# A ViT block with routed experts: scatters of dispatched rows in bursts of three

## What was changed

Within each of the four runs, GpSimd waits before the fourth and the seventh scatter until all earlier ones of the run have landed. It also waits for the landing of all of run 0 before it begins run 1. The number, the order and the content of the scatters stay the same.

```diff
+        BURST = 3
...
             def dispatch(r):
                 c, lo, hi = RUNS[r]
                 for k in range(lo, hi):
+                    if k > lo and (k - lo) % BURST == 0:
+                        pool.wait_ge(s_scat[r], 16 * (k - lo))
                     PO.indirect_dma_start(dbuf[:, :], bass.IndirectOffsetOnAxis(ap=pos[:, c, k:k + 1], axis=0),
                                           h1[:, k, :], None).then_inc(s_scat[r], 16)
...
             dispatch(0)
+            pool.wait_ge(s_scat[0], 16 * (RUNS[0][2] - RUNS[0][1]))
             dispatch(1)
             second_choice(0)
             dispatch(2)
```

## The program it belongs to

```python
scores = jnp.sqrt(jax.nn.softplus(flat @ gate_w))
_, indices = jax.lax.top_k(scores + gate_bias, 2)
weights = jnp.take_along_axis(scores, indices, axis=1)
weights = weights / jnp.clip(weights.sum(axis=-1, keepdims=True), 1e-06)
combine = combine.at[jnp.arange(N)[:, None], indices].add(weights)
y = _expert(flat, w1s, w2s, w3s)                  # shared expert
# for each expert e:  silu(min(x @ w1, 10)) * clip(x @ w3, -10, 10) @ w2
routed = jnp.einsum('etd,te->td', out_e, combine)
h = _layernorm(h + y + routed)
```

## The kernel as it stood

| | |
|---|---|
| median of 3 runs | 658.39 us (655.45 to 661.45) |
| profiled execution | 656.61 us, span 654.8 us |
| mean granted TensorE clock | 0.952 |
| PE busy | 581.6 us (89%) |
| DVE busy | 452.8 us (69%) |
| ACT busy | 353.0 us (54%) |
| POOL busy | 179.4 us (27%) |
| chain that ended last, by engine | PE 70%, DVE 9%, POOL 8%, issue 7% |
| chain that ended last, POOL dbuf L1522 | 6% |
| L1522, the scatters, x36 | 39.4 us busy, mean 1095 ns, first start 277.6, last 327.7 us |

### One profiled run, no edit

One profiled execution on the slowest core, in us unless ns is written; L12 is line 12 of the kernel. 1 busy time (PEld: TensorE's weight loads), 2 busy tenths in 40 slices (PEclk: granted clock), 3 DMA queues, 4 the chain that ended last, 5 costly groups with the idle time before them and its releaser, 6 DMA issues.

```text
span 654.8 us, 15546 instructions
## 1 busy us (share of the span) xinstructions
PE 581.6 (89%) x4574; PEld 450.8 (69%) x4575; DVE 452.8 (69%) x1064; ACT 353.0 (54%) x644; POOL 179.4 (27%) x207
## 2 busy tenths in 40 slices
PE   8899989899898769887769999999999999999971
PEld 6777878778787655565547767777777777777751
DVE  0366978879788767879726766666566667666885
ACT  2777687776877606553324455455445444554434
POOL 3002414224143232178700122122112212221312
PEclk9999999899999558989969999999999999999996
DMA  8333546265442414222211111111111111111703
GB/s 326 130 97 141 170 123 174 81 185 163 128 144 76 131 57 114 68 84 80 76 41 28 43 42 31 40 42 42 28 42 42 41 30 42 42 32 39 239 1 108
DMA packets 56825, 57.99 MB, mean 89 GB/s; under 512 B 22832, under 2 KB 52800, under 8 KB 55648
## 3 DMA queue, kind: packets, MB, share of 16 engines
q1 hardware_dynamic: 52896, 49.63, 26.1%
q0 software_dynamic: 3904, 8.06, 3.6%
HBM read 41.83 MB, written 15.83 MB: 88 GB/s over the span
## 4 chain that ended last, share of the span: by engine, by line
PE 70%; DVE 9%; POOL 8%; issue 7%; ACT 3%; DMA 2%; SPq 0%; ACTq 0%; DVEq 0%; POOLq 0%
PE bank L697 26%; PE bank L718 11%; PE bank L536 7%; PE bank L707 6%; POOL dbuf L1522 6%; PE bank L575 3%; PE bank L614 3%; PE bank L563 3%; PE bank L551 3%; PE bank L626 3%; PE bank L685 2%; POOL rout L1485 1%; PE bank L629 1%; PE bank L649 1%; DVE arena L1013 1%
## 5 line engine op out<-in xcount | busy, mean ns | idle before, releaser
L697 PE MATMUL bank<-W,arena 128*128 (+1 forms) x1220 | 212.9, 331 | 0.0
L697 PEld LDWEIGHTS bank<-W,arena 128*128 128x128 f16 x1220 | 121.2, 99 | 74.8 <-issue 5.0
L718 PE MATMUL bank<-W,arena 128*128 (+1 forms) x1098 | 102.9, 249 | 10.1 <-DVE arena L1218 10.1
L718 PEld LDWEIGHTS bank<-W,arena 128*128 128x128 f16 x1098 | 93.8, 99 | 18.8 <-DVE arena L1218 11.5
L1218 DVE SCALAR_TENSOR_TENSOR arena<-bank,sct,arena 128x384 f16<-128x384 f32 x86 | 49.1, 613 | 77.8 <-ACT arena L928 77.8
L1544 POOL DMA_INDIRECT ybuf<-arena,slot x43 | 41.8, 971 | 219.8 <-ACT arena L936 219.8
L1232 DVE SCALAR_TENSOR_TENSOR arena<-arena 128x384 f32<-128x384 f32 x122 | 71.9, 590 | 4.2
L922 ACT ACTIVATE arena<-bank,sct 128x384 f32<-128x384 f32 x86 | 50.1, 582 | 42.9 <-PE bank L697 41.6
L707 PE MATMUL bank<-con,arena 128*128 128x128 f32 x366 | 54.5, 283 | 14.2 <-issue 7.8
L1227 DVE TENSOR_SCALAR arena<-bank,sct 128x384 f32<-128x384 f32 x86 | 58.0, 675 | 8.1 <-PE bank L697 7.7
L536 PE MATMUL bank<-arena,par 128*96 128x288 f32 x192 | 62.2, 416 | 0.9 <-ACT arena L830 0.5
(11 more groups left out here) (166 smaller groups left out, 890.7 us busy)
## 6 DMA issues: line engine op xcount, KB each, us to landing
arena<-xT SPq DMA_DIRECT2D x8, 864.0 KB, 4.7
stage<-w_all SPq DMA_DIRECT2D x9, 768.0 KB, 4.4
stage<-w_all SPq DMA_DIRECT2D x5, 1344.0 KB, 7.1
W<-w_all SPq DMA_DIRECT2D x4, 1344.0 KB, 6.9
arena<-dbuf SPq DMA_DIRECT2D x43, 96.0 KB
dbuf<-arena SPq DMA_DIRECT2D x6, 679.0 KB, 9.4
W<-ybuf SPq DMA_DIRECT2D x3, 1152.0 KB, 9.5
xbuf<-arena SPq DMA_DIRECT2D x8, 216.0 KB, 4.5
```

The source lines that it names most:

```text
L697: m = pe.matmul(bank[2 * k + n][:, 0:I // 2], xT16[:, b, lo, tail, :], W16[:, bass.ds(off + at + col, I // 2)], start=(z == 0), stop=(z == ...
L718: m = pe.matmul(bank[6][:, 0:C], hhT[:, lo, ic, :], W16[:, bass.ds(off + at + ic * C, C)], start=(ic == 0 and z == 0), stop=(ic == IC - 1 ...
```

## On the chip

The kernel now needs 2.1% more time.

The kernel with the change takes 671.16 us against 657.22 us (medians of ten executions each), a ratio of 1.0208 with a 95% interval of 1.017 to 1.0246: 13.9 us more. One of the ten executions with the change was slow, 1480.21 us, and does not enter the ratio; the others lie between 668.47 and 678.14 us. The profiled execution took 669.51 us, with a span of 667.6 us and a mean granted clock of 0.943.

A forecast was written before the change was run, and what follows sets the result against it. The prediction took GpSimd's chain of 36 scatters, for which TensorE waits, as the bound: 658.4 + 13.5 = 671.9 us, or 671.5 us with the possible saving on long scatters half weighed in; range 667 to 675.5 us.

The forecast's parts named there:

- The path: At TensorE's 8.66 us idle time before the first slot tile: any lengthening of the scatter phase reaches TensorE in full.
- The size of a wait: On GpSimd between scatters: about 1.53 us per wait, 1.2 us if issue overlaps; nine cost 11.5 to 14.5 us.
- The slower scatter behind a pause: On GpSimd: a scatter that follows a pause takes about 0.08 us longer, 1.04 against 0.97 us.
- The give-back: In the two long scatters: if too many outstanding stalled them, the waits remove up to 3.6 us; VectorE collision thought likelier.
- half weighed in: In the total: the possible saving on the two long scatters lowers the sum from 671.9 to 671.5 us.
- the first twenty matmuls as slow as they were: On TensorE after its idle time: the slow restart, 6.12 us, is already paid once; a longer pause adds little.
- the tiles behind running as before: In the tiles after the slot tiles begin: no change in time expected.

## Review

### Why the prediction was right

- **The path.** The prediction said that TensorE, idle for 8.66 us before the first slot tile, would take over every microsecond by which the scatter phase grows, that is the time from the first to the last start of the 36 scatters into `dbuf`. The phase grew from 50.1 to 62.3 us, and TensorE's idle time from 8.66 to 20.89 us, by 12.2 us both. With four more shared tiles ahead of the slot tiles, which leave TensorE idle there for no more than 0.21 us, the same waits moved the time from 651.0 to 652.3 us only, which is within the noise, although they made the phase 13.9 us longer. That shows that the cost runs by way of this one wait of TensorE.

- **The main cause.** Nine times GpSimd waits for the landing of a scatter that it has only just started. A landing comes 2.4 us after the start, the next start 0.27 us behind it, where without a wait the next start comes after 1.27 us. With the same nine waits set on the scatter one earlier, whose landing is covered by the next scatter, the kernel took only 659.2 against 656.9 us. With a wait after every scatter, 33 instead of nine, it took 700.7 us, and the phase grew by 1.40 us per wait as against 1.36 us with nine. Each scatter was alone in the queue there and still took 0.97 us on GpSimd and 2.4 us to land (medians). So it is the uncovered landing, neither the wait as such nor the smaller number in flight, and it adds up wait by wait.

- **The size of a wait.** The prediction took 1.53 us, or 1.2 us if the issue time overlapped. Most waits cost 1.38 us (2.65 - 1.27): the landing takes 2.38 us rather than 2.5, and the rest from landing to next start is 0.27 us. Six of the nine waits left GpSimd idle for 1.66 to 1.69 us, the other three for 1.73, 1.85 and 2.12 us, behind slower landings. Less the 0.30 us of issue that stood there before, the nine come to 13.1 us of new idle time, inside the 11.5 to 14.5 us forecast; the phase grew by 12.2 us only, mostly because the scatters themselves became 0.7 us shorter in all. The Trainium skill, page "DMA: Bandwidth & Descriptors", section "Anatomy of one DMA — SWDGE (gpsimd) path", gives about 2.0 us fixed plus bytes / 436 GB/s for a DMA from GpSimd and puts most of the fixed part down to the write's receipt; for 128 rows of 776 bytes that makes an estimate of 2.2 us. The traces agree with that total, with 2.3 us at the least and 2.4 to 2.5 us at the median, 2.4 us even with 33 waits, where each scatter is alone in the queue. No run here shows what the fixed part is made of.

- **The slower scatter behind a pause: a small miss.** The prediction added 0.08 us per wait, from scatters of 1.04 us behind a pause. Those follow an arithmetic instruction of GpSimd. Behind a wait for a landing eight of nine took 0.95 to 0.97 us, and the ninth, of 1.25 us, ended 0.83 us after a VectorE instruction of 0.56 us, as the long ones below do after theirs. So this term, 0.7 us for nine waits, is nought.

- **The give-back.** Two scatters of 2.39 and 3.18 us might have come from too many in flight, and the waits would then have won back up to 3.6 us. The prediction held VectorE to be the likelier reason. It took 0.4 us off its sum and called that half weighed in, but half of 3.6 us is 1.8 us, and no row gives the 0.4. The two were 1.97 and 2.93 us with the waits, and the 36 scatters became 0.7 us shorter in all. With and without the change each long scatter ended 0.82 to 0.84 us after a long VectorE instruction with two inputs in SBUF. When one such instruction was cut into eight, the 3.18 us scatter gave way to three of at most 1.28 us, and the other stayed at 2.37 us. And with a wait after every scatter, so that none of the others was in flight, two were still long, 1.62 and 2.79 us, and ended 0.84 us after the same two VectorE instructions. So the number in flight has no part in it, and what the change won back, 0.7 us, came from where the scatters happened to start beside these instructions. The Trainium skill, page "SBUF — State Buffer", section "SBUF: two separate sides", states an exclusive lock on the ports that VectorE and GpSimd share, which an instruction of VectorE with two SBUF inputs takes against a GpSimd instruction that reads SBUF. The traces fit it as far as the scatter waits for VectorE: it still needs 0.83 us behind the end of the VectorE instruction, almost its whole 0.96 us.

- **The total.** 671.5 us was forecast and 671.2 us measured. That the two are so close is luck in part: the forecast started from 658.4 us, where the kernel before took 657.2 us in the ten executions, so it added 13.1 us where 13.9 us came, and the terms don't match one by one. In the profiled executions the first slot tile started 11.9 us later (the scatters had begun 0.3 us earlier), TensorE's first twenty matmuls then took 5.05 instead of 6.12 us, so that the slot tiles ran 10.9 us behind, and near the end the twenty matmuls behind a gap of 2.50 us took 5.09 us instead of 3.41 us, which made most of another 1.9 us. That is 12.8 us of span. The granted clock of 631 to 646 us was 0.89, against 1.00 at 620 to 635 us, the same stretch of the kernel before. The prediction had neither term: it left the first twenty matmuls as slow as they were, and the tiles behind running as before. Whether the change brings the slow matmuls near the end about is open: with 33 waits, and with the nine waits on the scatter one earlier, they took 3.41 us there, behind gaps of 2.50 and 2.48 us. The remaining 1.1 us between 12.8 and 13.9 us lies within the spread of the runs.

### What to carry to other kernels

A wait for a DMA that was issued just before costs the time from its start to the next start less one issue interval, here 2.65 - 1.27 = 1.4 us, each time, with bursts of three as with single scatters. If scatters must be held back, wait for one that is at least a landing time old: set on the scatter one earlier, nine waits made the phase 1.6 us longer instead of 12.2 us. Ask first which engine waits for the last of them, since the same waits cost 13.9 us where TensorE idled for the scatters and 1.3 us, within noise, where four more tiles of other work stood in front.

### What the runs showed of the hardware that was not expected

- A scatter that GpSimd starts during a long VectorE instruction with two SBUF inputs (64x1536 or 128x2688, f32 and f16 to f16) ends 0.82 to 0.84 us after it, whether it starts 0.26 us into it or 1.06 us; cut into pieces of 336 columns, the same work stretched the scatters by only 0.2 to 0.3 us. VectorE paid for the cut with 3.91 instead of 3.01 us. The delay is on GpSimd's side alone: the whole 3.01 us instruction ran nine times in the kernel before and took 3.01 us each time.
- TensorE's first twenty matmuls behind its idle time took 5.0 to 6.1 us instead of 3.4 us at full clock, after 5.92 us of idle time (5.04), 8.66 us (6.12), 20.89 us (5.05) and 54.89 us (5.35): a longer pause did not make them slower. The granted clock was 0.55 at 333 to 340 us of the kernel before and 0.71 at 345 to 352 us with the change, where these matmuls run, and 1.00 in the 7 us behind each.
- Moving four shared tiles ahead of the slot tiles made the kernel itself 5.9 us faster (651.0 against 656.9 us, ratio 0.9893 with 0.9841 to 0.9945).
